# The first attention of a two-layer block: one shared list of steps, taken by each engine in a sequence of its own

**Profile.** How to read it: one execution, slowest core, us unless ns; L and a number is a source line. 1 busy time by engine, 2 the same in 40 slices (tenths; PEclk the granted TensorE clock), 3 DMA queues, 4 the chain that set the end, 5 groups by cost and what they waited for, 6 DMA issues and landing times. The chain is left out here.

```text
span 1213.6 us, 22843 instructions
## 1 busy us (share of the span) xinstructions
PE 1137.9 (94%) x7043; PEld 1005.7 (83%) x7043; DVE 873.9 (72%) x2761; ACT 693.3 (57%) x1969; POOL 642.8 (53%) x659
## 2 busy tenths in 40 slices
PE   5769999999997999999999899999999989999998
PEld 4558878878886888888888788998989978879987
DVE  6789899999997766434332367577686878788857
ACT  3678978978986433222222267665565654556542
POOL 5689998989997431000000017676578676224430
PEclk9999999999999999999999999999999999999999
DMA  5755655655565306981000114343343355314434
GB/s 176 231 148 141 165 148 143 163 140 152 152 159 128 87 1 183 313 237 35 0 1 1 39 33 148 123 130 113 103 135 131 123 183 195 92 57 122 125 110 164
DMA packets 148518, 152.60 MB, mean 126 GB/s; under 512 B 23625, under 2 KB 136786, under 8 KB 148146
## 3 DMA queue, kind: packets, MB, share of 16 engines
q1 hardware_dynamic: 144994, 141.86, 40.9%
q0 software_dynamic: 3408, 9.34, 2.1%
HBM read 54.65 MB, written 46.18 MB: 83 GB/s over the span
## 5 line engine op out<-in xcount | busy, mean ns | idle before, releaser
L97 PE MATMUL bank<-wvo_hi,pc_hi_a 128*128 128x256 f32 x512 | 144.5, 282 | 4.4 <-DVE pc_lo_a L1167 4.3
L1578 ACT ACTIVATE act_g_f<-bank 128x512 f32<-128x512 f32 x64 | 38.2, 598 | 191.4 <-PE bank L99 191.4
L1639 DVE TENSOR_TENSOR hid_f<-act_g_f,bank 128x512 f32<-128x512 f32 x64 | 44.0, 687 | 143.1 <-ACT act_g_f L1578 143.1
L99 PE MATMUL bank<-wvo_hi,pc_lo_a 128*128 128x256 f32 x512 | 144.1, 281 | 0.0
L98 PE MATMUL bank<-wvo_lo,pc_hi_a 128*128 128x256 f32 x512 | 143.8, 281 | 0.0
L139 POOL TENSOR_TENSOR rstd<-mv,half 128x4 f32<-128x4 f32 x12 | 12.2, 1021 | 248.3 <-DVE mv L134 248.3
L740 ACT ACTIVATE probs_a<-bank,nbias_a,roots_a 128x128 f32<-128x128 f32 x256 | 113.9, 468 | 0.0
L97 PEld LDWEIGHTS bank<-wvo_hi,pc_hi_a 128*128 128x128 f32 x512 | 97.4, 190 | 12.3 <-DVE pc_lo_a L1167 6.7
L892 POOL TENSOR_TENSOR roots_a<-ss_a,half 128x8 f32<-128x8 f32 (+1 forms) x65 | 105.4, 1622 | 0.8 <-DVE ss_a L824 0.5
L665 PEld LDWEIGHTS bank<-k_turned_a,q_a 128*128 128x128 f32 x512 | 63.7, 192 | 47.6 <-issue 36.7
L1107 ACT ACTIVATE probs_a<-probs_a,nmin_a 128x128 f32<-128x128 f32 x256 | 99.5, 392 | 5.6 <-DVE nmin_a L1151 5.3
(11 more groups left out here) (290 smaller groups left out, 3916.9 us busy)
## 6 DMA issues: line engine op xcount, KB each, us to landing
rows_in<-blank_f SPq DMA_DIRECT2D x8, 2193.0 KB, 21.2
q_turned_a<-q_blocks_a SPq DMA_DIRECT2D x128, 128.0 KB, 2.6
k_turned_a<-k_blocks_a SPq DMA_DIRECT2D x128, 128.0 KB, 2.6
turned_a<-blocks_a SPq DMA_DIRECT2D x128, 128.0 KB, 2.6
staged<-blocks_a SPq DMA_DIRECT2D x32, 512.0 KB, 2.7
turned_a<-staged SPq DMA_DIRECT2D x128, 128.0 KB, 2.9
xs_raw_f<-rows_in SPq DMA_DIRECT2D x39, 129.0 KB
y_tok_f<-rows_out SPq DMA_DIRECT2D x4, 1024.0 KB, 9.0
```

What stands on the lines that cost most here:

```text
L97: nc.tensor.matmul(out, w[0], x[0], start=start, stop=False)
L99: return nc.tensor.matmul(out, w[1], x[0], start=False, stop=stop)
L1639: nc.vector.tensor_tensor(hid[:, i % 2, :], act_g[:, i % 2, :], u_bank[i % 2][:, :], ALU.mult).then_inc(sem("up_read"), 1)
```

**Timings so far.**

| | before |
|---|---|
| median of 3 runs | 1216.21 us (1215.26 to 1221.29) |
| profiled execution, its own time | 1215.36 us |
| its span in the trace | 1213.6 us |
| PE busy | 1137.9 us (94%) |
| DVE busy | 873.9 us (72%) |
| ACT busy | 693.3 us (57%) |
| POOL busy | 642.8 us (53%) |

**Computes.**

```python
q = (hidden_states @ Wq).reshape(B, Sq, H, D)
k = (encoder_hidden_states @ Wk).reshape(B, Skv, H, D)
v = (encoder_hidden_states @ Wv).reshape(B, Skv, H, D)
q = rmsnorm(q, gq)
k = rmsnorm(k, gk)
scores = jnp.einsum('bqhd,bkhd->bhqk', q, k) * scale
attn = jax.nn.softmax(scores, axis=-1)
out = jnp.einsum('bhqk,bkhd->bqhd', attn, v)
out = out.reshape(B, Sq, H * D)
return out @ Wo
...
x = x + jnp.tanh(g_xattn[0]) * _L0_xattn_ref(_layernorm(x, axis=-1), ctx_1024, ...)
x = x + jnp.tanh(g_ffn[0]) * _L0_ffn_ref(_layernorm(x, axis=-1), ...)
```

**Change tried.** A function `placed` sorts the shared list anew for each engine. Each kind of step gets two shifts, counted in places of the list: the first for steps ahead of the scores of unit 4, the second for the steps from there on; negative is earlier. Steps of one kind keep their order, and on TensorE K, Q and X, which share three banks, are one kind ahead of that point and after it. SyncE keeps its order. Two waits are added on VectorE: the norm of the next stage waits until all keys are turned, and the sum of a key's squares until the one before it is done.

```diff
--- before.py
+++ after.py
@@ -447,6 +447,28 @@
             order.append(("FF", 0, fed))
             fed += 1
     return order
+
+
+def placed(order, moved, together):
+
+
+
+    settled, last, keyed = order.index(("S", 4, 0)), {}, []
+    for k, step in enumerate(order[:-1]):
+        kind = together.get(step[0], step[0])
+        place = k + moved.get(kind, (0, 0))[k >= settled]
+        last[kind] = max(place, last.get(kind, place))
+        keyed.append((last[kind], k, step))
+    return [step for *_, step in sorted(keyed)] + order[-1:]
+
+
+
+FIRST_PLACES = {
+    "tensor": {"C": (0, -2.1), "S": (0, 5.4), "VO": (-8.1, 0), "W": (0, -2.3), "ring": (-10.7, 0)},
+    "scalar": {"CT": (-361, 0), "Ch": (0, -4.5), "EX": (-4.9, 0.7), "Kc": (-2.9, 9.2), "Qc": (-10.8, 0), "Qq": (-6.9, 16.2), "Th": (0, -5.3), "VO": (-8.4, 44.4), "WK": (-31.5, 0), "WQ": (-27.7, -66.8), "X": (-5.1, 0)},
+    "vector": {"CN": (0, 22), "CT": (0, 33.5), "Cl": (0, -5.2), "GN": (-139.1, 0), "Kr": (0, 8.5), "LA": (0, -58.9), "LM": (0, -25.5), "LNA": (-162.4, 0), "LNB": (-4.3, 0), "LNF": (0, -35.2), "Qc": (0, -5.7), "Qr": (2.3, 11.5), "Sm": (0, 0.6), "TK": (1.4, 4.6), "TQ": (-3, 4.4), "TV": (0, -2.7), "VO": (-2.2, 58.3), "WK": (-156, 0), "X": (0, -2.5)},
+    "gpsimd": {"KH": (-10.1, -2.9), "LNA": (-282.8, 0), "LNF": (0, -28.1), "NB": (0, -0.8), "RT": (-11.9, -6), "Rp": (1.3, 0), "Tl": (0, -10.3), "WQ": (-17.5, -43.4)},
+}
 
 
 def first_attention(nc, core, block, w, a, norm, norm_after, packed, feed):
@@ -618,7 +640,7 @@
                     pe.wait_ge(sem({"Q": "q_squared", "K": "k_copied", "X": "x_split"}[old[0]]), count(*old))
                 return ring_bank[at % 3]
 
-            for name, n, i in order:
+            for name, n, i in placed(order, FIRST_PLACES["tensor"], dict.fromkeys(("K", "Q", "X"), "ring")):
                 if name == "FF":
                     fed("start", 0, *feed.inside[i])
                     continue
@@ -689,7 +711,7 @@
         @block.scalar
         def _(act):
             fed = feed.steps["scalar"](act)
-            for name, n, i in order:
+            for name, n, i in placed(order, FIRST_PLACES["scalar"], {}):
                 bank = bank_of(name, n, i)
                 if name == "FF":
                     fed("start", 0, *feed.inside[i])
@@ -760,10 +782,12 @@
         @block.vector
         def _(dve):
             fed = feed.steps["vector"](dve)
-            for name, n, i in order:
+            for name, n, i in placed(order, FIRST_PLACES["vector"], {}):
                 bank = bank_of(name, n, i)
                 p = n // 2
                 if name == "FF":
+                    if feed.inside[i][0] == "LNB":
+                        dve.wait_ge(sem("k_blocks_made"), U)
                     fed("start", 0, *feed.inside[i])
                 elif name == "LNF":
                     norm_after.statistics(dve, 0)
@@ -817,6 +841,8 @@
                                             w["gain"][:, 0:1], None, ALU.mult).then_inc(sem("q_copied_late"), 1)
                 elif name == "Kr":
                     dve.wait_ge(sem("k_copied"), n + 1)
+                    if n:
+                        dve.wait_ge(sem("k_summed"), n)
                     if n >= 2:
                         dve.wait_ge(sem("roots_ready"), n - 1)
                     for h in range(QH):
@@ -873,7 +899,7 @@
             nc.gpsimd.memset(q_sq[:, :, P:P + 1], P * EPS).then_inc(sem("eps_made"), 1)
             pool.wait_ge(sem("half_made"), 1)
             pool.wait_ge(sem("ident_made"), 1)
-            for name, n, i in order:
+            for name, n, i in placed(order, FIRST_PLACES["gpsimd"], {}):
                 p = n // 2
                 if name == "FF":
                     fed("start", 0, *feed.inside[i])
```

**Forecast.** TensorE and VectorE were taken to share the limit in the first attention, with a looser opening. Gains of 6.6 + 1.5 + 2.8 us made 10.9 us, hence 1205 us, with 8 chances in 10 for 1189 to 1218 us.

**Effect.** The edit cost 5.1% of the run time.

| | before | after |
|---|---|---|
| median | 1216.95 us (1215.26 to 1221.29, 4 runs) | 1279.42 us (1277.78 to 1281.89, 4 runs) |
| span of the profiled execution | 1213.6 us | 1279.0 us |
| PE busy | 1137.9 us | 1156.9 us |
| DVE busy | 873.9 us | 962.0 us |
| ACT busy | 693.3 us | 692.0 us |

The kernel became slower: the ratio is 1.0509, with a 95% interval of 1.0475 to 1.0544. VectorE runs the same 2761 instructions, yet is busy for 88.1 us longer. TensorE is busy for 19.0 us longer on the same 7043 matmuls; its granted clock is 0.981 over the span after, and 0.991 before.

What follows compares the result with a forecast made beforehand.

Steps and rivals of the forecast that it cites:

- 2.2 us to spare in 30: First attention: VectorE's free time in the 30 us before each change of group, counted on as the gain at each.
- The change removes no arithmetic: Whole kernel: the change only moves steps and adds two waits on vector counts that should long be reached.
- The relief at the changes of group: First attention: three changes of group each leave TensorE 3.93 us idle; 2.2 us won at each, 6.6 us in all.
- the scores' wait: TensorE's scores waited 22.7 us for ScalarE's exponentials; mostly the same idle time, so only 1.5 us added.
- The opening: Start of first attention: projections move ahead some ten places; a quarter of 11.0 us TensorE idle time, 2.8 us, won.
- The wait of 8.7 us for the split of the key weights: One wait in the opening, with the 11.0 us of idle time of the two stretches behind it.
- a loop from the scores through the exponentials and back: Attention: later scores let this loop set the pace, 0.2 us more for each of 64 units, 1229 us; slower 0.13.
- Two added waits: VectorE: the only additions, waits on vector counts that should long be reached; no time was counted for them.

**Why the prediction was wrong.**

The prediction was 1205 us, 1189 to 1218 us, faster by over 0.5% with a chance of 0.68. The kernel took 1279.42 us against 1216.95 us, 62.5 us slower.

**The main cause.** The change makes VectorE's squares of the keys (one instruction per head multiplies a 128x128 key block with itself and sums) run at the same time as GpSimd's 128x512 instructions, and they stand still under them. The mean of one went from 0.301 to 0.659 us, 92.2 us more over 256 of them, in a stage where VectorE had 2.2 us to spare in 30; from 100 to 400 us it was then busy for 299.86 us. With every new sequence kept and only that instruction changed (a reduction with one input from SBUF in place of a product with two) the kernel took 1192.41 us, 87.0 us less. The same edit in the kernel before is worth 5.5 us. So up to 81.5 us of the changed kernel's time hang on this encounter, give or take the 2.8 us by which the kernel before differs between the two comparisons. A shorter instruction gives more in a stage that VectorE fills: four free squares took 0.91 us in the timeline before (230.71 to 231.62 us) and the reduction 0.671 us, which for 64 units is 15.3 us, by estimate, in place of 5.5. The encounter is then 72 to 82 us.

**The step that failed: "The change removes no arithmetic", taken to mean that durations stay.** The forecast put the price of new company at nothing, with no reason given: it added up waits alone, as if every instruction kept its duration. But the 0.28 us of a square held because all of the squares in the stretch read (195 from 100 to 370 us) ran while GpSimd took roots of 128x8 values. The diff has two shifts that end this: sums of squares later by 8.5 places, roots earlier by 6. They cut the distance between a sum and the roots that need it from about 22 places to about 8. In the changed kernel no square ran under a roots step from 100 to 430 us, and 88 of 196 took over 0.4 us. The timelines of both engines before, beside these two shifts, were there to be read.

The Trainium skill, page "SBUF — State Buffer", section "Who interferes with whom", says that a VectorE instruction with two SBUF inputs contends with a GpSimd instruction that reads SBUF. The same page of the Trainium skill, section "SBUF: two separate sides", says that of two such instructions whoever starts first gets the shared port pair for the whole instruction and the other fully blocks. The trace agrees in that each of the 88 long squares began behind the start of a 128x512 instruction of GpSimd and ended 0.15 us after the end of one, and that the edit to one input took the delay away. It differs for the roots: they ran 1.64 us and read SBUF, and none of 195 squares under them took over 0.29 us. That the ports are the reason is what the page gives; the runs show the delay, not what makes it.

**The relief at the changes of group, and of the scores' wait, put at 6.6 and 1.5 us.** The mechanism was right and the size too small. With the one-input edit in both kernels, the new sequences are 1208.74 - 1192.41 = 16.3 us faster, where 10.9 us had been forecast (2.8 us of them for the opening). TensorE is then busy 30.00 us in the 30 us from 160 us on, where in the kernel before it was 26.12 us and with the one-input edit in the old sequences 26.45 us. So the whole of the idle time there went, not only the 2.2 us that VectorE had to spare. The scores' wait for the exponentials fell from 22.7 to 2.0 us. In the measured kernel this gain was not to be seen. (81.5 - 16.3 = 65.2 us comes near the 62.5 us measured by arithmetic alone: it is the same four medians, and no check.)

**The opening, put at 2.8 us.** TensorE was busy 17.17 us from 40 to 60 us, in place of 15.43, but 11.13 in place of 13.54 us from 60 to 80 us, where VectorE was already full. The wait of 8.7 us for the split of the key weights, which the forecast pointed to, gave way to one of 9.4 us for the split of the contexts. VectorE began the maximum of the scores of unit 8 at 87.1 us in place of 86.2, so the opening gave nothing in this kernel. With the one-input edit in both kernels it began it at 79.4 in place of 84.8 us, so the new opening is worth 5.4 us once the squares are not held up.

**The rival that was named, a loop from the scores through the exponentials and back, at 1229 us.** It had the right sign and the wrong cause: the scores' wait for the exponentials fell from 22.7 to 0.3 us. A cost by TensorE's own new order is ruled out as well: with that order alone put back behind the opening the kernel took 1283.0 us, and with it kept and the one instruction changed 1192.41 us.

**Two added waits.** They were put at nothing, and VectorE's idle times bear this out: the squares' group shows 1.7 us in all, for a copy on ScalarE, and the norm of the next stage, from 400 to 600 us, shows 0.0 us.

**What stays open.** With only the chain of the norms moved in the kernel before (copies of the keys, squares, sums, roots and scaling of the keys), it took 1262.34 us, 48.2 us more. The squares there explain 27.4 us of busy time. GpSimd stood idle for 46.6 us ahead of the roots from 100 to 370 us, where before it had not; how the loss splits between the two is not known. So a sum that lies close to the roots may cost by itself, as a wait, when it is slow. The run at 1192.41 us shows only that it costs nothing when the sum is short. With this chain put back in the changed kernel it took 1235.6 us, 18.9 us over the time before, and why is open as well; TensorE's wait for the exponentials was 30.4 us there. A version that keeps the sums' new places and the squares' old company was tried once, with the roots 14.5 and the scaling of the keys 11.4 places later. It took 1319.38 us, with VectorE and GpSimd each waiting for the other; only 88 of 164 squares were back under the roots.

**What to carry to other kernels.**

Before two engines' sequences are moved against each other, look at what VectorE's instructions run beside on GpSimd: a duration in the profile is that of its present company. Here this held for the product with two SBUF inputs, and by the timeline for the one-input norm of the tokens too. If the mean of a group rises at the same count and shape, look in the other engine's timeline at the moment where the long ones end. If the sensitive instruction can be replaced, the new order can be kept: here its replacement was worth 87.0 us in the new order, and the order itself 16.3 us. The reduction that showed this takes a maximum; a right sum of squares that is not held up, or the sum on another engine, was not run.

**What the runs showed of the hardware.**

- The custom VectorE instruction behind a product with a sum (128x128, two inputs from SBUF) takes 0.28 us alone or beside a GpSimd power of 128x8 (195 of 195), and up to 1.36 us in the timeline shown (1.44 us over the stage) when it starts behind a 128x512 instruction of GpSimd. All 88 that took over 0.4 us ended 0.15 us behind the end of such an instruction.
- A reduction with one input from SBUF (128x512 to 128x4) took 0.671 us on average in the sequences where the squares stood still, and 0.671 us in those where they did not (both from 100 to 370 us): it took no notice of GpSimd.
- The norm of the tokens (one input, 128x256, per-partition scalars) took 0.993 us on average before, over nine of them from 100 to 400 us, and 0.396 us in the new sequences. Seven of the nine took 1.13 to 1.18 us; each ran beside GpSimd's 128x512 scaling of the keys and ended 0.15 us behind it, as this one and its neighbour on GpSimd (start us, duration us):

```profile
182.84 1.18 DVE L149 TENSOR_SCALAR xn_a<-x_sb,mv,rstd 128x256 f32<-128x256 f32 x1
```

```profile
182.83 1.04 POOL L898 TENSOR_TENSOR k_raw_a<-k_raw_a,roots_a 128x512 f32<-128x512 f32 x1
```

  The change moved them out of this company. In the old sequences with the one-input edit the mean was 0.607 us, from 100 to 360 us. The Trainium skill, page "SBUF — State Buffer", section "Who interferes with whom", names this kind of instruction among those that can use both port pairs; that the ports are the reason here was not tested.
